# Gated passes 2 to 4 of a graph network: TensorE makes the products of the first two left-over batches and turns the last sums ahead of the slot products

## The edit

In passes 2 to 4 (`left_first`) the order of TensorE's work in a tile becomes: the first `oct_`, left-over batches 0 and 1, the turning of the sums of the tile before, the grid, the second `oct_`, the first product, left-over batches 2 and 3. Before, the grid stood ahead of the turning, and all four batches behind the first product. The flag that clears a bank of the sum at its first product moves from the grid to batch 0. The other passes and the other engines' programs stay as they are. The whole diff:

```diff
--- before.py
+++ after.py
@@ -512,6 +512,10 @@
             return Six(at.i - 1), at.jj - 1
         return (Six((at.jj - 1) // SIX - 1), (at.jj - 1) % SIX) if at.jj > SIX else (None, 0)
 
+    def left_first(p):
+
+        return 0 < p < P_GIN1
+
     def is_flat(p):
 
         return p >= P_GIN1
@@ -1327,7 +1331,7 @@
                 to = b // SB * AGG if p < P_GIN1 else 0
                 for x in range(3):
                     last = mm(acc[:, to:to + H], hot, parts[0:rows, x, b, :],
-                              start=x == 0 and (b == 0 or p < P_GIN1 and b == GB // 2), stop=False)
+                              start=x == 0 and not left_first(p) and (b == 0 or p < P_GIN1 and b == GB // 2), stop=False)
                 if p == 0:
                     last = mm(acc[:, to + H:to + H + 1], hot, ones_b[0:ROWS, 0:1], start=False, stop=False)
             last.then_inc(rows_used, 1)
@@ -1349,7 +1353,8 @@
                 for x in range(3):
                     n = H + (1 if p == 0 and x == 2 else 0)
                     last = mm(acc[:, to:to + n], ohs[:, h * P:(h + 1) * P], ring[:, u * LB + b, x * H:x * H + n],
-                              start=False, stop=end and x == 2 and closes)
+                              start=x == 0 and left_first(p) and b == 0 and to % (2 * AGG) == 0,
+                              stop=end and x == 2 and closes)
             if end:
                 last.then_inc(tile_summed, 1)
 
@@ -1425,15 +1430,23 @@
 
             if s is not None:
                 oct_(s, 0)
-            grid(at)
-            if prev is not None:
-                turn_sums(prev)
+            if left_first(at.p):
+                left_over_batch(at, 0)
+                left_over_batch(at, 1)
+                if prev is not None:
+                    turn_sums(prev)
+                grid(at)
+            else:
+                grid(at)
+                if prev is not None:
+                    turn_sums(prev)
             if s is not None:
                 oct_(s, 1)
             if prev is not None:
                 first_product(prev)
-            left_over_batch(at, 0)
-            left_over_batch(at, 1)
+            if not left_first(at.p):
+                left_over_batch(at, 0)
+                left_over_batch(at, 1)
             if prev is not None and at.p != P_GCN:
                 second_product(prev)
             left_over_batch(at, 2)
```

## What the kernel has to compute

```python
def step(feat, _):
    transformed = jnp.einsum('nd,khd->knh', feat, W) + b[:, None, :]
    msgs = transformed[etypes, src]
    a = jax.ops.segment_sum(msgs, dst, num_segments=num_nodes)
    feat = _gru_cell(a, feat, w_ih, w_hh, b_ih, b_hh)
    return (feat, None)
feat, _ = jax.lax.scan(step, h, None, length=STEPS)
...
x = _layernorm(x + _L0_gnn_ref(...))          # 4 gated steps
x = _layernorm(x + _L1_gnn_ref(...))          # two GIN convolutions
x = _layernorm(x + _L2_gnn_ref(...))          # GCN and batch norm
x = _layernorm(x + _L3_gnn_ref(...))          # SAGE
```

## Baseline

| what | value |
|---|---|
| time, median of 3 runs | 7859.46 us (7838.2 to 7868.76) |
| profiled execution, its own time | 7843.65 us |
| its span | 7841.7 us |
| TensorE (PE) busy | 6201.8 us, 79% |
| VectorE (DVE) busy | 6593.8 us, 84% |
| ScalarE (ACT) busy | 3459.2 us, 44% |
| GpSimd (POOL) busy | 4713.4 us, 60% |
| 3000 to 3500 us: PE, DVE busy | 432.95 us, 408.26 us |
| 3000 to 3500 us: granted clock, DMA share | 0.98, 0.85 |
| 3000 to 3500 us: L1387, two for each tile | x138 |
| chain that ended last, by line | PE L1329 8%, DVE L2215 8%, DMA of bounce_f to work 7%, DVE L2209 5%, PE L1312 5% |

### Profiler output for the unedited kernel

The page is one execution under the profiler, slowest core; times in us unless marked ns, Lnnn a source line. Parts: engine busy times, 40 slices in busy tenths (PEclk is TensorE's granted clock), DMA queues, the critical chain, the costliest instruction groups (busy, mean ns, idle before and its releaser), DMA issues.

```text
span 7841.7 us, 319419 instructions
## 1 busy us (share of the span) xinstructions
PE 6201.8 (79%) x131955; PEld 5450.9 (70%) x131956; DVE 6593.8 (84%) x14185; ACT 3459.2 (44%) x9794; POOL 4713.4 (60%) x4207
## 2 busy tenths in 40 slices
PE   3777777769988888888888878866678877756887
PEld 2444554568888887888788867766667777746777
DVE  8999999958887887888788878878889988886988
ACT  1555555544444444444455534422233432225665
POOL 2455454546665665766677666767755557655554
PEclk7899899989999999999999999988899999878998
DMA  3211121167788888888888888888888788847776
GB/s 98 87 56 62 61 65 62 55 185 210 212 218 226 218 220 227 227 221 220 231 214 217 226 250 261 265 265 266 266 243 230 227 247 258 242 138 208 210 210 176
DMA packets 940895, 1525.15 MB, mean 194 GB/s; under 512 B 339640, under 2 KB 568921, under 8 KB 936588
## 3 DMA queue, kind: packets, MB, share of 16 engines
q1 hardware_dynamic: 699820, 875.20, 38.3%
q10 hardware_dynamic: 126656, 456.61, 17.4%
q0 software_dynamic: 113056, 174.29, 12.0%
HBM read 966.21 MB, written 539.36 MB: 192 GB/s over the span
## 4 chain that ended last, share of the span: by engine, by line
DVE 40%; PE 27%; DMA 13%; DVEq 9%; issue 7%; ACT 3%; SPq 1%; POOL 0%; ACTq 0%; POOLq 0%
PE ps_agg L1329 8%; DVE work L2215 8%; DMA work<-bounce_f 7%; DVE work L2209 5%; PE ps_pair L1312 5%; DMA bounce_f<-work 4%; DVE work L2178 4%; PE ps_agg L1229 4%; DVE work L1996 4%; DVEq L2213 3%; DVE work L1988 3%; PE ps_agg L1351 2%; DVE work L2192 2%; PE ps_gate L1387 2%; DVE work L2198 1%
## 5 line engine op out<-in xcount | busy, mean ns | idle before, releaser
L1120 POOL DMA_INDIRECT work<-node_rows,work x3528 | 3896.7, 1105 | 2114.9 <-issue 1246.7
L1329 PE MATMUL ps_agg<-work 128*128 128x64 bf16 (+1 forms) x40866 | 1512.3, 197 | 531.8 <-DVE work L2215 476.7
L1312 PE MATMUL ps_pair<-rows_now,work 128*128 128x64 bf16 x44064 | 1686.6, 197 | 267.7 <-DMA work<-src_onehots 141.4
L1329 PEld LDWEIGHTS ps_agg<-work 128*128 128x128 bf16 (+1 forms) x40866 | 1419.4, 100 | 600.1 <-issue 596.0
L1312 PEld LDWEIGHTS ps_pair<-rows_now,work 128*128 128x128 fp8e4 x44064 | 1568.7, 101 | 294.3 <-issue 281.4
L1593 ACT ACTIVATE work<-ps_pair 120x512 f32<-120x512 f32 x1632 | 956.6, 587 | 1114.2 <-PE ps_pair L1312 891.0
L2209 DVE TENSOR_TENSOR work<-work 128x320 f32<-128x320 f32 (+1 forms) x1862 | 1120.7, 644 | 372.6 <-DMA work<-bounce_f 370.6
L2215 DVE TENSOR_TENSOR work<-work 128x320 f32<-128x320 f32 (+1 forms) x1862 | 1118.9, 644 | 82.1 <-issue 3.4
L2178 DVE TENSOR_TENSOR work<-iota_bf,dl_all 128x640 bf16<-128x640 bf16 (+1 forms) x1862 | 1111.0, 639 | 23.8 <-issue 16.2
L1351 PE MATMUL ps_agg<-work 128*128 128x64 bf16 x27048 | 1067.4, 195 | 56.3 <-issue 36.0
L1351 PEld LDWEIGHTS ps_agg<-work 128*128 128x128 bf16 x27048 | 966.7, 100 | 146.9 <-issue 61.5
(11 more groups left out here) (362 smaller groups left out, 9298.7 us busy)
## 6 DMA issues: line engine op xcount, KB each, us to landing
bounce_f<-work ACTq DMA_DIRECT2D x918, 480.0 KB
work<-bounce_f SPq DMA_DIRECT2D x882, 480.0 KB
work<-src_onehots SPq DMA_DIRECT2D x918, 256.0 KB
work<-node_rows,work POOLq DMA_INDIRECT x3528
hs<-grid_vals SPq DMA_DIRECT2D x49, 960.0 KB, 4.9
rows_now<-node_rows SPq DMA_DIRECT2D x35, 768.0 KB, 8.4
src_onehots<-work SPq DMA_DIRECT2D x17, 1536.0 KB, 5.1
work<-left_recs SPq DMA_DIRECT2D x882, 20.0 KB
```

The lines of the kernel that those rows point to most:

```text
L1120: pool.indirect_dma_start(out=ring[:, at.slot6() * LB + b, 0:3 * H], out_offset=None, in_=table_of(at.p), in_offset=bass.IndirectOffsetOnA ...
L1312: last = mm(to[:, a * H:(a + 1) * H], oh[s.buf()][:, EIGHT * m + a, :], rows_now[:, s.chunk() * CHUNK + EIGHT * m + a, x * H:(x + 1) * H], ...
L1329: last = mm(acc[:, to:to + H], hot, parts[0:rows, x, b, :], start=x == 0 and (b == 0 or p < P_GIN1 and b == GB // 2), stop=False)
```

## Expected

The prediction took a loop between VectorE and TensorE to bound passes 2 to 4. First tile 0.33 us plus second tile 0.1 us, over 147 pairs, added 63 us: 7920 us, range 7850 to 8030.

## On the chip

The edit cost 0.58% of the run time.

The changed kernel takes 7901.09 us (median of 11 runs, 7878.43 to 7929.81) against 7857.76 us for the kernel before in the same comparison. The ratio is 1.0058, with a 95% interval of 1.0042 to 1.0073: slower by 43 us. The profiled execution has a span of 7905.7 us against 7841.7 us.

A forecast was written before the change was run, and what follows sets the result against it.

The forecast's parts named there:

- a ring between both: Passes 2 to 4: a loop between VectorE and TensorE bounds the kernel, not either engine alone; waits 136.1 and 145.7 us.
- The prediction's strongest case for the other side: Moved products fill TensorE's waits; half of 0.53 us a tile comes back, about 7780 us; faster by over 0.5%: 0.13.
- the turning is the harmful half: Passes 2 to 4: the turning, now ahead of the grid, waits for L2237, which VectorE runs behind L2215.
- 0.33 us a pair on the first tile: First tile: turning, grid, second octet and first product begin 0.33 us later, on the path once a pair through the gate.
- mostly hidden: Second tile: block begins 1.27 us later but no gate hangs on it; 0.1 us for TensorE's used-up slack against stalls.
- 147 pairs times 0.43 us: Passes 2 to 4: 0.43 us more for each of 147 pairs, 63 us in all.

## Afterwards

### Why the prediction was right on the time and wrong on where it lies

**The main cause.** The change makes the kernel slower by 43 us (ratio 1.0058, 1.0042 to 1.0073) because in the second tile of every pair the grid now stands behind a turning that waits for VectorE's sum, and VectorE takes that sum only after the last split and three operations on the pair's features. TensorE is idle there for 1.59 us, most of it with the grid's parts ready, and has no spare time left up to the product that feeds the next gate. With the turning ahead of the grid in second tiles only, the kernel took 7941.15 us, 1.009 of the kernel before (1.0072 to 1.0109); in first tiles only, 7867.74 us, 0.9994 (0.9978 to 1.001). With the full change and the sum taken ahead of the split the loss was gone: 7861.74 us, 0.9993 (0.9971 to 1.0014). In pass 4 the granted clock also falls behind this wait, as told below.

**That neither engine but a ring between both sets the pace: right.** TensorE's wait for the parts, 145.7 us in 2000 us of the kernel before, looked like something to fill. With only the two batches moved ahead it fell to 111.0 us and the time stayed, at 0.9988 (0.9967 to 1.0008). The prediction's strongest case for the other side, half of that wait given back and 7780 us, is refuted by this run: the wait was TensorE's spare time in a ring that goes through VectorE's split, and not a loss.

**That the turning is the harmful half: right.** With the turning moved alone and the batches left in place the kernel took 7931.53 us, 1.008 (1.0054 to 1.0106), with the same 13.44 us between pairs as the full change. The Trainium skill, in "PSUM — Partial Sum Buffer", section "Engine vs sequencer instructions", states that matmuls start and complete in program order. The changed kernel's trace agrees: the split ended at 2602.66, and the grid began at 2604.36, straight behind the turning that had waited until 2603.98.

**Where in the pair it costs: wrong.** The prediction put 0.33 us a pair on the first tile, whose product feeds the gate, and called the second tile "mostly hidden", with 0.1 us. It judged each tile by itself: in the second tile the turning starts 1.27 us later but no gate hangs on it. What it did not add up is that TensorE needs 5.86 us from one turning to the next without a pause. The turning of the second tile starts 2.55 us behind the split, so the next one can't start before 8.41 us; VectorE alone would let it start at 8.34 us, as measured with the first tile only. So the second tile alone holds the first tile's block back as far as both do: with it alone the common distance between pairs is 13.49 us, against 13.19 before. The 0.33 us of the first tile measured 0.20 us of distance when it stood alone, and no loss of time at all. Part of the difference is the signal: the prediction let 0.15 us pass between VectorE's sum and the turning, and in that run it is 0.06 us (the sum ends at 2557.12, the turning starts at 2557.18).

**The sum: near the mark, and that is luck.** 147 pairs times 0.43 us gave 63 us and 7920 us; measured are 43 us and 7901 us, inside 7850 to 8030. The larger term, 0.33 us for the first tile, belongs to a half of the change that costs nothing alone, and the smaller, 0.1 us for the second tile, to the half that costs everything. A flat amount for each of 147 pairs is not what the traces show either. In passes 2 and 3 the undisturbed distance between pairs grows from 13.19 to 13.44 us, 24 of the 37.0 us that these passes grow in the profiled executions. In pass 4, where VectorE also normalises six tiles at a time, the undisturbed distances do not grow (41.7 us for three pairs before, 41.5 us changed), and yet the pass grows by 20.6 us.

**What the prediction did not have: the clock.** In pass 4 the turning's wait is 1.95 us, and behind such waits TensorE's granted clock falls to 0.50, 1.2 GHz: 51.2 us of the pass are at it in the changed kernel, 10.2 us in the kernel before. With the turning moved alone, or moved in second tiles only, it is 61.4 us in both; with the batches alone, the early sum or first tiles only it is 6.8 to 13.7 us. That is worth up to half of the added time, about 20 us in the changed kernel, an estimate. It is read from traces: no run changed the clock alone. And over all runs the mean granted clock of the changed kernel, 0.926, is not below the 0.925 of the kernel before, while its profiled execution has 0.922 and a span 64 us longer, where the medians are 43 us apart. So the shares of the longer ring and of the clock in the 43 us are not settled.

**Why a longer ring can be free.** With the turning ahead in first tiles only, or with the early sum in both, the undisturbed distance in passes 2 and 3 is as long as 13.40 or 13.42 us, and these passes take 13.9 and 23.5 us more than before. The time is that of the kernel before all the same, because pass 4 takes 11.9 and 9.2 us less: three undisturbed distances in turn are 41.3 and 40.5 us there, against 41.7. In these two kernels TensorE has 0.76 and 0.49 us to spare ahead of the first tile's block, where the full change has none.

**What stays open.** Each sum of distances comes from one execution, and pass 1, with the same program everywhere, varies from 701.9 to 715.6 us, so amounts of 10 us in a pass are no more than indications. No run took pass 4 apart or held the clock. Why the second tile alone costs more (1.009) than the full change (1.0058) is not explained beyond its lower clock, 0.923 over its runs. And the order in which VectorE would take the sum behind the split but ahead of the pair's features, which alone would shorten the 2.55 us, was not tried.

### What to carry to other kernels

Before an instruction is moved ahead of another on an in-order engine, ask of each what it waits for and which of the two answers comes last: work that waits for nothing may move into a gap, work that waits for a later producer holds back all that stands behind it. Idle time inside a ring through another engine need not be a loss to be filled; here it was spare time that absorbs disturbances. Add up the ring over its full period, here two tiles, because a delay in a tile on which nothing hangs reaches the next one through the engine's own backlog. Do it for each pass that has other work, and look at the granted clock behind every new wait: here one wait of 1.95 us in a pair went with a lower clock, and two of 1.22 us did not.

### What the runs showed of the hardware

TensorE has gaps in these passes that nothing in the profile explains ("issue"): in the changed kernel 103 gaps of over 0.15 us, 117.4 us in all, half of them over 0.98 us; in the kernel before 117 gaps and 112.0 us. In the kernel before with the early sum, where TensorE waits 1.22 us for the split in front of nearly every grid, only 21 gaps and 21.4 us are left, so most of them seem to be covered by that wait. Whether they cost time depends on what else TensorE has to spare: with the turning ahead in first tiles only, 102 gaps and 105.8 us are left and the time is that of the kernel before. What they are, no run here shows. The Trainium skill, in "Runtime: NRT & Kernel Launch", section "Instruction fetch mechanics", states that an engine's sequencer fetches the next block of instructions by its own DMA queue while it executes, at a cost that is mostly hidden. Whether these gaps are such fetches was not tested.

The granted clock fell behind some of TensorE's waits and gaps and not behind others. In pass 4 of the changed kernel, where the turning waits 1.95 us in nearly every pair, 15 stretches are at 0.50, and 10 of them begin within 2 us of such a turning; with the turning ahead in second tiles only it is 13 of 17. In pass 4 of the kernel before with the early sum, where TensorE waits twice in a pair but 1.22 us each time, 3 stretches are at 0.50. The same 48 products of the grid took 1.60 us at a granted clock of 1.00 and 2.76 us at 0.50.
